# Node degrees from counts per tile of sorted edges instead of one outer product per tile, with the x scaling and the slot keys rearranged

**Profile.** The page is one execution under the profiler, slowest core; times in us unless marked ns, Lnnn a source line. Parts: engine busy times, 40 slices in busy tenths (PEclk is TensorE's granted clock), DMA queues, the critical chain, the costliest instruction groups (busy, mean ns, idle before and its releaser), DMA issues.

```text
span 2485.5 us, 67120 instructions
## 1 busy us (share of the span) xinstructions
PE 2233.3 (90%) x22096; PEld 1502.2 (60%) x22096; DVE 2027.0 (82%) x5408; ACT 1069.0 (43%) x2470; POOL 776.5 (31%) x764
## 2 busy tenths in 40 slices
PE   8994899999999999779999489999999899999992
PEld 8983566666654444445545236777777357777772
DVE  5567999999968999788888758888888288888886
ACT  0011777777710000100001366666665556666663
POOL 0022011111100000000000207777777067777770
PEclk9996699999999999889999699999999999999996
DMA  3000244444498888468773253333343533343431
GB/s 89 0 19 9 91 182 181 181 181 181 192 356 280 264 267 270 149 202 250 244 242 122 82 197 97 97 101 97 98 99 78 218 84 98 98 101 97 100 89 53
DMA packets 124398, 362.57 MB, mean 146 GB/s; under 512 B 46291, under 2 KB 54205, under 8 KB 122525
## 3 DMA queue, kind: packets, MB, share of 16 engines
q1 hardware_dynamic: 93340, 315.68, 37.6%
q0 software_dynamic: 21104, 43.69, 7.5%
q10 hardware_dynamic: 9872, 2.15, 0.4%
HBM read 251.73 MB, written 109.71 MB: 145 GB/s over the span
## 4 chain that ended last, share of the span: by engine, by line
PE 48%; DVE 23%; issue 16%; DVEq 2%; ACT 2%; DMA 0%; POOL 0%; ACTq 0%; SPq 0%; POOLq 0%
PE pc L1707 18%; DVE kept L1350 8%; PE pb L1717 6%; PE pa L1921 5%; PE pa L1694 5%; PE pb L1722 5%; PE pw L1792 2%; PE pb L1792 2%; DVE kept L1410 2%; PE pa L1861 1%; DVE kept L1345 1%; DVE kept L1468 1%; DVE kept L1422 1%; DVE kept L1474 1%; DVEq L1350 1%
## 5 line engine op out<-in xcount | busy, mean ns | idle before, releaser
L688 POOL DMA_INDIRECT kept<-rel_table,big x640 | 660.0, 1031 | 353.2 <-issue 192.0
L1921 PE MATMUL pa<-big,g 128*128 128x448 f16 x2744 | 542.4, 355 | 5.1 <-issue 5.1
L1707 PE MATMUL pc<-dis,hT 128*128 128x448 f16 x2304 | 462.1, 355 | 4.6 <-DVE hT L1172 4.6
L1921 PEld LDWEIGHTS pa<-big,g 128*128 128x128 f16 x2744 | 263.3, 99 | 239.1 <-issue 11.9
L759 ACT ACTIVATE g<-pa,big 128x128 f32<-128x128 f32 x1024 | 278.2, 382 | 275.0 <-PE pa L1694 259.6
L1707 PEld LDWEIGHTS pc<-dis,hT 128*128 128x128 f16 x2304 | 216.2, 98 | 207.9 <-issue 5.1
L1165 DVE TENSOR_SCALAR dis<-iota,big 128x448 f16<-128x448 f16 x1152 | 327.4, 348 | 0.4 <-PE pc L1707 0.4
L1350 DVE TENSOR_SCALAR kept<-iota,kept 128x196 f16<-128x196 f16 x1568 | 319.3, 281 | 0.0
L1861 PE MATMUL pa<-big,g 128*128 128x448 f16 x1372 | 316.2, 353 | 0.8 <-POOL big L711 0.8
L1172 DVE TENSOR_TENSOR hT<-g,hT 128x512 f16<-128x512 f32 (+1 forms) x384 | 201.4, 550 | 107.5 <-ACT hT L759 107.4
L759 ACT ACTIVATE big<-pw 128x784 f32 (+2 forms) x245 | 190.6, 778 | 83.4 <-PE pw L1878 39.1
(11 more groups left out here) (269 smaller groups left out, 2900.9 us busy)
## 6 DMA issues: line engine op xcount, KB each, us to landing
big<-a_dram SPq DMA_DIRECT2D x196, 784.0 KB, 4.3
a_dram<-big SPq DMA_DIRECT2D x14, 5488.0 KB, 15.2
big<-list_dram SPq DMA_DIRECT2D x128, 288.0 KB
rel_table<-big SPq DMA_DIRECT2D x98, 256.0 KB, 2.0
kept<-rel_table,big POOLq DMA_INDIRECT x640
big<-rec_dram SPq DMA_DIRECT2D x128, 30.5 KB
out<-big SPq DMA_DIRECT2D x6, 448.0 KB
rec_dram<-kept ACTq DMA_DIRECT2D x64, 30.5 KB, 2.9
```

The costliest lines, as they stand in the source:

```text
L688: pool.indirect_dma_start(out=part_rows[:, at.q * OT + t, :], out_offset=None, in_=rel_tables[d], in_offset=bass.IndirectOffsetOnAxis(ap=r ...
L1707: mm = pe.matmul(pc[:, at.s, 0:KEYS], picks_kept[:, at.s, half, t, :], keys_hot[:, at.s, t, :], start=(t == 0 and half == 0), stop=(t == B ...
L1921: mm = pe.matmul(pa[:, s, 0:GB], g16[:, half, h, :], a_blocks[:, s, h, :], start=(h == 0 and half == 0), stop=(h == NODE_TILES - 1 and hal ...
```

**Timings so far.**

| | before |
|---|---|
| median of 3 runs | 2483.6 us (2482.51 to 2485.36) |
| profiled execution: its own time | 2487.56 us |
| profiled execution: span | 2485.5 us, 67120 instructions |
| busy share of the span | PE 90%, VectorE 82%, PE weight loads 60%, ScalarE 43%, GpSimd 31% |
| the chain that ended last, by engine | PE 48%, VectorE 23%, issue 16% |
| granted TensorE clock, first ten of 40 slices | 9 9 9 6 6 9 9 9 9 9 |

**Computes.**

```python
deg  = segment_sum(ones, dst, N); dis = where(deg > 0, rsqrt(deg), 0)
norm = dis[src] * dis[dst]
h = x
for W, b in ((W0, b0), (W1, b1), (W2, b2)):               # GCN
    h = relu(segment_sum((h @ W)[src] * norm[:, None], dst, N) + b)
x = layernorm(x + log_softmax(h, axis=1))
ew = (edge_weight - min) / (max - min + 1e-08)
def rgcn(h, W, root, b):                                   # 4 relations
    m = sum((edge_type == r)[:, None] * (h[src] @ W[r]) for r in range(4))
    return segment_sum(m * ew[:, None], dst, N) + h @ root + b
x = layernorm(x + rgcn(relu(rgcn(x, W1, root1, b1)), W2, root2, b2))
```

**Change tried.** The degrees are counted in two steps. The first `dst` of every tile is spread by TensorE to all partitions (to subtract it from each edge's `dst`) and to one tile per partition. Sixteen comparisons of VectorE, each over all 832 tiles, mark the edges whose distance from their tile's first node is 0 to 15, and for each of them 7 matmuls with one moving column sum the marks over the edges: 16 counts per tile, tiles on partitions. Then 7 turns of 16 outer products build the same 98x64 histogram, with the counts multiplied into one side. The working tiles of this lie in `tab` (and `big`), and the turns first wait for x. Between the turns VectorE also takes the maxima of |x| that it took of the scaled x before.

The running sum of 13 counts is one scan. x is turned and `dis` spread in turns, chunk by chunk, and VectorE multiplies x out of PSUM by `dis` into `hT`, in place of ScalarE's copy and GpSimd's product. The 13 fetches of windows land in three groups (6, 4 and 3 columns), and keys are made, turned and kept by group; the check of the windows comes after. The flag also holds the sum of the histogram, so that an edge more than 15 nodes from its tile's first leads to the other branch, where the full count is done as before. The normalisation of the weights and the offsets of `dst` are moved behind the flag.

```diff
@@ -110,6 +110,13 @@
 LO_WINS = LO // DW
 COLUMN_HIS = P // LO_WINS
+NEAR = 16
+COUNT_TILES = -(-TILES // P)
+LAST_COUNTED = TILES - (COUNT_TILES - 1) * P
+LANDED = (range(0, 6), range(6, 10), range(10, 13))
 EPS = 1e-5
 F32 = mybir.dt.float32
...
@@ -646,19 +671,14 @@
                                base=0, pattern=[[1, P]], channel_multiplier=-1).then_inc(consts_made, 1)
-            pool.wait_ge(block_ready, 1)
-            for c in range(WCOLS):
-                pool.indirect_dma_start(
-                    out=slots_i[:, c * 2 * DE:(c + 1) * 2 * DE], out_offset=None, in_=slots,
-                    in_offset=bass.IndirectOffsetOnAxis(ap=block_i[:, c:c + 1], axis=0),
-                ).then_inc(slots_landed, 16)
-            pool.wait_ge(x_kept, CHUNKS)
-            for c in range(CHUNKS):
-                nodes = slice(c * CN, (c + 1) * CN)
-                pool.wait_ge(dis_ready, c + 1)
-                pool.tensor_tensor(hT[:, nodes], hT[:, nodes], dis[:, nodes], ALU.mult).then_inc(x_scaled, 1)
+            pool.wait_ge(block_ready, ROWS_READY)
+            for landed, columns in zip(slots_landed, LANDED):
+                for c in columns:
+                    pool.indirect_dma_start(
+                        out=slots_i[:, c * 2 * DE:(c + 1) * 2 * DE], out_offset=None, in_=slots,
+                        in_offset=bass.IndirectOffsetOnAxis(ap=block_i[:, c:c + 1], axis=0),
+                    ).then_inc(landed, 16)
             pool.wait_ge(ext_ready, 1)
             pool.partition_all_reduce(ext_all, ext, P, bass.bass_isa.ReduceOp.max).then_inc(ext_reduced, 1)
...
@@ -759,17 +779,16 @@
                 return act.activation(out_, in_, func, **kw)
-            act.wait_ge(hist_kept, 1)
-            act.activation(hist_dis[0:HI, :], hist_sum[0:HI, :], ACT.Sqrt, bias=ones[0:HI, 0:1])\
-               .then_inc(root_ready, 1)
-            for c in range(CHUNKS):
-                act.wait_ge(x_turned, c + 1)
-                act.activation(hT[:, c * CN:(c + 1) * CN].rearrange("p (t n) -> p t n", n=P), pw_t if c % 2 else pa_t,
-                               ACT.Copy).then_inc(x_kept, 1)
-            for c in range(CHUNKS):
-                act.wait_ge(dis_spread, c + 1)
-                act.activation(dis[:, c * CN:(c + 1) * CN].rearrange("p (a n) -> p a n", a=2),
-                               (pw if c % 2 else pb)[:, :, 0:HALF], ACT.Copy).then_inc(dis_ready, 1)
+            def roots_and_dis(n):
+                act.wait_ge(hist_kept, n + 1)
+                act.activation(hist_dis[0:HI, :], hist_sum[0:HI, :], ACT.Sqrt, bias=ones[0:HI, 0:1])\
+                   .then_inc(root_ready, 1)
+                for c in range(CHUNKS):
+                    act.wait_ge(dis_spread, CHUNKS * n + c + 1)
+                    act.activation(dis[:, c * CN:(c + 1) * CN].rearrange("p (a n) -> p a n", a=2),
+                                   (pw if c % 2 else pb)[:, :, 0:HALF], ACT.Copy).then_inc(dis_ready, 1)
+            roots_and_dis(0)
             def copy_indices(table_rows, ring, n, first=0, last=TURNS):
...
@@ -1065,32 +1085,62 @@
                 v.sem_inc(ring.wide_added, 1)
             v.memset(ones[:, :], 1.0).then_inc(ones_ready, 1)
             then(v.memset(zeros16, 0.0))
+            then(v.memset(ones16[:, :], 1.0))
+            then(v.memset(placed_by, 0.0))
+            then(v.memset(first_t, 0.0))
+            then(v.memset(count16, 0.0))
             v.wait_ge(consts_made, 8)
             then(v.tensor_copy(iota[:, :], iota_i))
             then(v.tensor_scalar(wstart[:, :], iota_i[:, 0:WIDES], float(WIDE), None, ALU.mult))
             then(v.tensor_copy(iota16[:, :], iota[:, 0:KEYS]))
             then(v.tensor_scalar(own_p[:, :], w4_i[:, 0:1], 1.0 / DW, None, ALU.mult))
-            then(v.tensor_copy(hist_iota, iota[:, 0:HI].unsqueeze(2).to_broadcast([P, HI, SLOTS])))
+            def make_hist_iota():
+                then(v.tensor_copy(hist_iota, iota[:, 0:HI].unsqueeze(2).to_broadcast([P, HI, SLOTS])))
+            make_hist_iota()
             v.wait_ge(loaded_dst, 16)
-            then(v.tensor_copy(first_i[:, :], dst_f[0:1, :].bitcast(I32).rearrange("p (c k) -> p c k", k=PT)[:, :, 0]))
-            then(v.tensor_copy(e_all[0:1, 0:PARTS], first_i[:, :]))
+            dst_i, part_i = dst_f[:, :].bitcast(I32), off_f[:, :].bitcast(I32)
+            then(v.tensor_copy(e_all[0:1, 0:TILES], dst_i[0:1, :]))
             v.sem_inc(ones_ready, 1)
-            dst_i, part_i = dst_f[:, :].bitcast(I32), off_f[:, :].bitcast(I32)
-            then(v.tensor_scalar(part_i, dst_i, LO.bit_length() - 1, None, ALU.arith_shift_right))
-            then(v.tensor_copy(hi_t, part_i))
-            then(v.tensor_scalar(part_i, dst_i, LO - 1, None, ALU.bitwise_and))
-            then(v.tensor_copy(lo_t, part_i))
-            with v.Fori(0, TURNS // 2) as i:
-                for s in range(2):
-                    tiles = bass.ds((i * 2 + s) * SLOTS, SLOTS)
-                    v.wait_ge(hist_used, i * 2 + (s + 1))
-                    v.tensor_tensor(hi_hot[:, s], hist_iota, hi_t[:, tiles].unsqueeze(1).to_broadcast([P, HI, SLOTS]),
-                                    ALU.is_equal)
-                    v.tensor_tensor(lo_hot[:, s], hist_iota[:, 0:LO],
-                                    lo_t[:, tiles].unsqueeze(1).to_broadcast([P, LO, SLOTS]), ALU.is_equal)\
-                     .then_inc(hist_hot, 1)
+            then(v.tensor_copy(first_i[:, :], dst_i[0:1, :].rearrange("p (c k) -> p c k", k=PT)[:, :, 0]))
+            v.wait_ge(once_summed, FIRST_SPREAD)
+            then(v.tensor_tensor(near16.rearrange("p (a n) -> p a n", a=2),
+                                 dst_i.rearrange("p (a n) -> p a n", a=2), pc[:, :, 0:TILES // 2], ALU.subtract))
+            for j in range(NEAR):
+                v.tensor_scalar(tile_hots[:, j, :], near16, float(j), None, ALU.is_equal).then_inc(hist_hot, 1)
+            then(v.tensor_copy(off_f[:, 0:PARTS].rearrange("p (a c) -> p a c", a=2),
+                               pc[:, :, 0:TILES // 2].rearrange("p a (c k) -> p a c k", k=PT)[:, :, :, 0]))
+            then(v.tensor_copy(first_t[:, 0:COUNT_TILES - 1], pw[:, 0, 0:COUNT_TILES - 1]))
+            then(v.tensor_copy(first_t[0:LAST_COUNTED, COUNT_TILES - 1:], pw[0:LAST_COUNTED, 0, COUNT_TILES - 1:COUNT_TILES]))
+            then(v.tensor_tensor(node_i.rearrange("p (t j) -> p t j", j=NEAR),
+                                 first_t.unsqueeze(2).to_broadcast([P, COUNT_TILES, NEAR]),
+                                 iota[:, 0:NEAR].unsqueeze(1).to_broadcast([P, COUNT_TILES, NEAR]), ALU.add))
+            counted = slice(0, COUNT_TILES * NEAR)
+            then(v.tensor_scalar(part_node_i, node_i, LO.bit_length() - 1, None, ALU.arith_shift_right))
+            then(v.tensor_copy(hi_t[:, counted], part_node_i))
+            then(v.tensor_scalar(part_node_i, node_i, LO - 1, None, ALU.bitwise_and))
+            then(v.tensor_copy(lo_t[:, counted], part_node_i))
+            v.wait_ge(once_summed, TILES_COUNTED)
+            full = (COUNT_TILES - 1) * NEAR
+            then(v.tensor_copy(count16[:, 0:full], pw[:, 1, 0:full]))
+            then(v.tensor_copy(count16[0:LAST_COUNTED, full:], pw[0:LAST_COUNTED, 1, full:full + NEAR]))
+            v.wait_ge(loaded_x, 16)
+            for t in range(COUNT_TILES):
+                at = slice(t * NEAR, (t + 1) * NEAR)
+                v.wait_ge(hist_used, t + 1)
+                v.tensor_tensor(hi_hot[:, t % 2], hist_iota, hi_t[:, at].unsqueeze(1).to_broadcast([P, HI, NEAR]),
+                                ALU.is_equal)
+                then(v.tensor_tensor(lo_hot[:, t % 2], hist_iota[:, 0:LO],
+                                     lo_t[:, at].unsqueeze(1).to_broadcast([P, LO, NEAR]), ALU.is_equal))
+                v.tensor_tensor(lo_hot[:, t % 2], lo_hot[:, t % 2],
+                                count16[:, at].unsqueeze(1).to_broadcast([P, LO, NEAR]), ALU.mult).then_inc(hist_hot, 1)
+                v.tensor_reduce(hmax[:, t:t + 1], xres_of(t), AX.XY, ALU.max, apply_absolute_value=True)
             then(v.tensor_copy(ident16[:, :], ident[:, :]))
...
@@ -1119,35 +1167,41 @@
             v.wait_ge(once_summed, CNT_SPREAD)
             then(v.tensor_copy(cnt, pc[:, 0, 0:WCOLS]))
             then(v.memset(pre[:, 0:1], 0.0))
-            for k in range(1, WCOLS):
-                then(v.tensor_tensor(pre[:, k:k + 1], pre[:, k - 1:k], cnt[:, k - 1:k], ALU.add))
-            v.sem_inc(pre_ready, 1)
+            then(v.tensor_tensor_scan(pre[:, 1:WCOLS], ones[:, 1:WCOLS], cnt[:, 0:WCOLS - 1], 0.0, ALU.mult, ALU.add))
+            v.sem_inc(block_ready, 1)
             v.wait_ge(once_summed, START_READY)
             then(v.tensor_copy(block_i[:, 0:WCOLS], pc[:, 1, 0:WCOLS]))
             v.tensor_scalar(block_i[:, 0:WCOLS], block_i[:, 0:WCOLS], SKIP.bit_length() - 1, None,
                             ALU.logical_shift_right).then_inc(block_ready, 1)
-            for c in range(CHUNKS):
```

(225 more changed lines are left out.)

42 lines of the change are left out of this document (27 added, 15 removed).

**After the run.** Faster: a run takes 5.0% less time than it did.

The changed kernel takes 2358.6 us (median of 4 runs, 2357.04 to 2360.93) against 2483.1 us before (median of 4, 2482.34 to 2485.36): 124.5 us less, a ratio of 0.9500 with a 95% interval of 0.9488 to 0.9512. The forecast was 2366 us with a range of 2350 to 2388.

The account below looks back on a forecast made before the run. The prediction took the prologue as serial and bound by TensorE's 832 outer products up to 163.16 us: 2483.6 - 113 - 12 + 3 = about 2362 us, raised to 2366 us for a possible half clock, range 2350 to 2388.

Parts of the forecast that it names:

- The prologue is serial, so what it loses comes off the time: Before the first GCN layer: nothing of that layer starts before the prologue ends, so prologue savings shorten the total.
- The count saves 113 us: Degree count in the prologue: 112 outer products replace 832, histogram ready near 50 us instead of 163, 113 us saved.
- TensorE may be granted half its clock in the count: Count turns: each takes up to twice 2.9 us on TensorE, giving 15 to 20 us back; partly allowed for.
- the 4 us added for this: Partial allowance for a half-granted TensorE clock in the count, raising the forecast from about 2362 to 2366 us.
- the two savings that were put 5.0 and 1.7 us too small: Savings forecast up to the histogram, 113 us, and from there to the first table, 12 us.
- 12 us behind the histogram: From histogram to first table: 53 us expected instead of 65, so 12 us saved.
- two causes forecast for them: Histogram to first table: seven maxima (7.5 us) move into the turns; the 10.7 us cast drops to at most 1.9.
- 3 us return between the layers 0 and 1: Between layers 0 and 1: offsets and weight work moved there stand in the open and cost some 3 us.
- Edges too far from their tile's first node send all to the other branch: Edges beyond 15 nodes make three layers gather 832 tiles, about 4,100 us; very unlikely, chance of slower 0.02.

**Why the prediction was right.**

The kernel became 124.5 us faster, 2483.1 to 2358.6 us, where 117 us (2366 us) were forecast. **The main cause is the count of the degrees:** it fell from 832 outer products on TensorE to 112, and the histogram was there at 45.1 us instead of 163.2. With the old count alone put back into the changed kernel it took 2473.4 us, so 114.8 us of the gain hang on it.

- **"The prologue is serial, so what it loses comes off the time": right.** The first table started 131.8 us earlier and the end came 124.5 us earlier by the medians, 130.5 us by the two profiled executions. In the traces the lead lost 3.2 us to work moved behind the first layer and 1.9 us in the relational layers, and gained some 4 us in the GCN layers; the 6 us between traces and medians are difference between executions. The relational layers alone varied from 930 to 939 us in kernels that share them.
- **"The count saves 113 us": right in kind, 5 us too small.** The sixteen comparisons and their 112 short matmuls were put at 12 us and took 6.8 (12.8 to 19.6 us): 0.29 us a comparison over 832 columns, 57 ns a matmul. A turn was put at 3.5 us, and the masks start every 3.2 us; as forecast it is VectorE that sets this, since TensorE waits 0.2 us for it in each turn and needs 3.0 us itself. The spreads ahead took 5.8 us instead of 4 to 5. The histogram came 118.0 us earlier.
- **"TensorE may be granted half its clock in the count": did not happen.** The granted clock was 1.00 from 20 to 40 us, and the products took 367 ns each by the records against 363 ns before. So the 4 us added for this were not needed. They and the two savings that were put 5.0 and 1.7 us too small would make the forecast 10.7 us too high; by the medians it was 7.4 us too high. A granted clock of 0.50 came later, at the start of the dense blocks, for 37.6 us in both kernels.
- **"12 us behind the histogram": 13.7 us, with one part that did not arrive.** The running sum by one scan took 0.18 us instead of 2.29, and the fetches of the windows started 2.1 us sooner behind the histogram, as forecast. But little of this reached the keys: VectorE's seven products out of PSUM stand ahead of them, so that it began the keys only 0.4 us sooner (28.9 instead of 29.3 us behind the histogram). Once VectorE waited for them these products came every 2.3 us and not every 3, paced by TensorE as forecast. The other 13.3 us lie between the first operation on the keys and the table, and two causes forecast for them are there. The maxima of |x|, 7.5 us, moved into the turns of the count, where they cost at most 0.2 us each. And the cast of 10.7 us in the kernel before was waiting for GpSimd's products of x: the same 128x1664 elements take 1.03 us when GpSimd is quiet. With seven unused GpSimd products of 128x896 added to the changed kernel the first table came 10.4 us later and the total rose by 10.8 us. With the old scaling of x put back one subtraction of 0.69 us took 15.3 us, the first table came 4.2 us later, and the total was 2365.3 us. The two causes are worth 17.1 us together, so some 4 us were given back in this stretch. The table waits 1.4 us for the flag now, which the kernel before read while it turned the keys; for the rest no run shows the cause.
- **Making the keys in three groups: not in the sum, rightly.** With one group the flag that lets the first layer start came at the same 95.25 us and the kernel took 2359.2 us. VectorE comes to the keys at 74.0 us, when it has done the products and the extremes of the weights, and the last fetch was issued at 67.9 us; nothing is left to be overlapped.
- **"3 us return between the layers 0 and 1": 3.2 us,** read from the trace.
- **"Edges too far from their tile's first node send all to the other branch": did not happen.** The first layer ran its dense blocks, and the only rows fetched by index are the 13 windows and the 640 fetches of the relational layers.

The Trainium skill, "SBUF — State Buffer", section "Who interferes with whom", says that VectorE and GpSimd share one pair of ports, which a VectorE operation needs if it has two SBUF inputs or runs in a two-port mode, while one outside those conditions does not contend. The traces agree: the cast (1.03 us alone) and the two-operand subtraction were held, and in the kernel before a one-input operation of 1.89 us on the same 1664 columns ran beside GpSimd's products in the time that it needs alone (1.88 us in the changed kernel with its keys made in one group). The same page and section of the Trainium skill say that whoever issues first holds the pair for the whole instruction. With the unused products that fits, as each operation lost about 1.7 us and a product takes 2.0 to 2.4 us; with the old scaling one operation waited until all seven products were done, which one held instruction of 2.0 us does not explain, and there the measurement decides. Why the engines take turns in one kernel and not in the other was not tried.

**What to carry to other kernels.**

Where the input is sorted, reduce within tiles before you scatter: 16 counts per tile of 128 edges turned 832 outer products into 112 and a few microseconds of comparisons, and it stayed almost a full gain (the histogram 118.0 us earlier, 114.8 us of the total), as the first layer starts only behind the count. Before you explain a slow VectorE operation by its shape, look at GpSimd's row of the timeline in the same microseconds; moving a product from GpSimd to VectorE can pay although VectorE is the busier engine (here the first table came 4.2 us earlier by it). And splitting a stage into groups by arrival brings nothing if its engine arrives after the last piece.

**What the runs showed that was not expected.**

- A VectorE operation can wait for a whole series of GpSimd products: 15.26 us for one that takes 0.69 us alone, ending 0.55 us after the seventh product. With the same seven products without semaphores between them, six VectorE operations lost about 1.7 us each instead.
- The 112 matmuls with one moving column and contiguous 128-column float16 weights came every 57 ns (6.36 us for all), while the 98x64 outer products, whose weights are taken with a step of 16 elements, come every 184 ns (152.8 us for 832). Their weight loads have a mean of 280 ns against 107 ns. Step, weight columns (98 against 128) and moving columns (64 against 1) all differ, and no run tried them apart; two loads of 98 contiguous columns in the changed kernel have 0.16 and 0.18 us.
- A granted clock of 1.00 did not mean full pace after a lull. From 46 to 50 us TensorE was busy for 1.6 us; then the first spread of `dis` took 3.33 us and the second, with the same shapes, 1.67 us, and the first seven turns of x took 1.51 us and the next seven 0.93 us. The granted clock reads 1.00 all the while.
- Executions of kernels with identical relational layers differ by up to 9 us there (930.0 to 938.9 us between the first and the last row fetch), more than some of the parts studied here; the start time of the first table, which the trace gives, was the better measure for those.
